# Layer transition of a two-layer attention kernel: the inverse norms of tile 16 move ahead of two GELUs, with two more activation-table changes

## The chip, the cores and the metric

One core of one Trainium2 chip. The metric is the device time of one execution, in microseconds, median over runs. TensorE is called PE, VectorE DVE, ScalarE ACT, GpSimd POOL and SyncE SP, as in the profile. Each engine works through its own program in order; the programs meet only at semaphores.

## The reference, cut to what matters

The input is 2048 tokens of 128 values. It is layer-normalised and goes through two branches, whose results are added to it: a small patch attention (done before the first layer loop here), and two layers of this:

```python
def _layer(x, wqkv, qs, ksc, wo, lg, lb, w1, b1, w2, b2):
    h = shift_token(x)                      # second half of the channels comes from the token before
    q, k, v = split(h @ wqkv, 3)            # 8 heads of 64
    q = l2norm(q) * qs;  k = l2norm(k) * ksc
    q, k = rotary_xpos(q, k)
    o = local_attention(q, k, v)            # windows of 64 tokens, each sees itself and the one before
    x = x + o @ wo
    h = layernorm(shift_token(x)) * lg + lb
    a, g = split(h @ w1 + b1, 2)            # 2 x 341
    return x + (a * gelu(g)) @ w2 + b2
```

All in float32.

## The kernel before, in words

The 2048 tokens are 16 tiles of 128 for the attention and 4 spans of 512 for the feed-forward. A tile number n runs over both layers: tiles 0 to 15 are layer 0, tiles 16 to 31 are layer 1. Five hand-written programs, one for each engine, run `step(t)` for t = -1 to 14 of a layer, and behind it the layer's last tile interleaved with the feed-forward. The order within each program is fixed by the order of the calls.

One tile's attention goes through these steps:

- PE `project_qk(n)` puts q and k into PSUM banks 0 and 1 (six 128x512 matmuls, L166 to L168), and counts `qk_ready`. It waits for `sq_done` of the tile before, since both use the same banks.
- DVE `rotate(n)` multiplies the projection by the cosine and the sine table (L1384, two instructions). ACT `norms(n)` squares it (L1153), and waits for both rotations (`rot_done`).
- DVE `sum_squares(n)` sums the squares for each head (L1374) and applies a floor (L1377, `ssc`). ACT `inverse_norms(n)` makes 1/norm of it as exp(-0.5 ln) (L1157 `lnss`, L1160 `rnorm`). 
- POOL `sum_rotated(n)` adds the rotated halves (L641), `scale_rotated(n)` multiplies by `rnorm` (L649).
- PE `turn(n)` transposes q and k (L844). ACT `take_q` and `take_k` (L1186, L1193) copy them to SBUF and count `qkt_evac`. PE `scores(n)` waits for both copies (L859 for the mask, L865).
- DVE `maxima` (L1438), ACT `exps` (L1204), POOL `normalize` (L655), PE `turn_probs` (L879), `weigh_values` (L896), `project_out` (L905) follow. PE `project_v(n)` puts v into bank 2; ACT `take_v` (L1181) copies it out.

The feed-forward works on span j in three parts c of the 341 hidden columns: PE `gates(j, c)` (L166 to L168), ACT `gelu(j, c)` (L1276), DVE `hidden(j, c)` (L1553, counts `hh_done`), PE `feed_out(j)` (L817, L820), DVE `add_out(j)` (L1418, counts `x2_done`). `gates` uses banks 3 and 4 or, every second time, 6 and 7; banks 6 and 7 are also those that `turn` writes.

ACT holds one table set at a time. Logarithm and exponential need "natural_log_exp_and_others", GELU needs "gelu_and_others"; squares and copies run with either. `preload_act_table_set` puts a table load (ACT_TABLE_LOAD) at its place in ACT's program.

In the transition from layer 0 to layer 1 the last feed-forward parts and the first two tiles of layer 1 are interleaved. The order of calls there:

- ACT: `gelu(3,0)`, `norms(16)`, `gelu(3,1)`, `gelu(3,2)`, table load, `inverse_norms(16)`, `norms(17)`; then the layer's loop: `take_q(16)`, `take_k(16)`, `take_v(16)`, `inverse_norms(17)`, `exps(16)`, ...
- DVE: `hidden(3,0)`, `sum_squares(16)`, `hidden(3,1)`, `hidden(3,2)`, `rotate(17)` twice, `add_out(2)`; then `sum_squares(17)`, `maxima(16)`, ...
- PE: `gates(3,0..2)`, `project_qk(17)`, `feed_out(2)`; then, in the loop, the wait for `hh_done`, `project_v(16)`, `turn(16)`, `scores(16)`, `project_qk(18)`, `project_v(17)`, `feed_out(3)`, `turn(17)`, ...
- POOL: `sum_rotated(16)`, `scale_rotated(16)`, `sum_rotated(17)`, `scale_rotated(17)`, `normalize(16)`, ...
- SP: `shift_next(2)` waits for `add_out(2)`; behind it on the queue are the transfer of k's last window (`pass_k_on(16)`) and those of v.

Of the kernel before, what the change touches and what calls it, by code (L numbers as in the profile page):

```python
# [114 lines left out]
def after(eng, sem, count):  # L115

    if not isinstance(count, int) or count > 0:
        eng.wait_ge(sem, count)
# [13 lines left out]
def there(t, count=TILES):  # L132

    return not isinstance(t, int) or 0 <= t < count
# [21 lines left out]
def span_of(n):  # L156

    return n % TILES // (TILES // SPANS)


def matmul3(pe, out, stationary, moving, start=True, stop=True):

    (s_hi, s_lo), (m_hi, m_lo) = stationary, moving
    pe.matmul(out, s_hi, m_hi, start=start, stop=False)  # L166
    pe.matmul(out, s_hi, m_lo, start=False, stop=False)  # L167
    return pe.matmul(out, s_lo, m_hi, start=False, stop=stop)  # L168
# [7 lines left out]
def build(nc, x, a_wqkv_t, a_wout_t, wqkv, q_scale, k_scale, wo, w1, w2, vectors_d,  # L176
          cos_d, sin_d, small_d, masks_d, out):
    ctx = ExitStack()
    with ctx:
# [245 lines left out]
        def gelu_of(j, c):  # L425

            return (gelu_early if j < 2 else gelu_late)[(3 * j + c) % 2]
# [259 lines left out]
        def _(pe):  # L687
# [10 lines left out]
            def input_tile(n):  # L698
                at = n % TILES * P
                return h_hi[:, at:at + P], h_lo[:, at:at + P]  # L700

            def project_qk(layer, n):
                if layer == 0:
                    pe.wait_ge(h_split, span_of(n) + 1)
                elif span_of(n) < SPANS // 2:
                    pe.wait_ge(h_split, SPANS + span_of(n) + 1)
                else:
                    pe.wait_ge(h_late_split, span_of(n) + 1 - SPANS // 2)
                after(pe, sq_done, n)
                for part in range(2):  # L710
                    span = slice(part * INNER, (part + 1) * INNER)
                    mm = matmul3(pe, qk_ps[:, span], input_tile(n),
                                 (wqkv_hi[:, layer, span], wqkv_lo[:, layer, span]))
                mm.then_inc(qk_ready, 1)
# [116 lines left out]
            for layer in range(LAYERS):  # L831
                def project_v(n):
                    after(pe, v_evac, n)
                    span = slice(2 * INNER, 3 * INNER)
                    matmul3(pe, v_ps, input_tile(n),
                            (wqkv_hi[:, layer, span], wqkv_lo[:, layer, span])).then_inc(v_ready, 1)

                def turn(n, part, first):

                    after(pe, pt_evac[part], n if first else n - 1)  # L840
                    after(pe, rot_scaled, 2 * n + (part + 1))
                    for c in range(CHUNKS):
                        at = part * INNER + c * P
                        mm = pe.transpose(turn_ps[:, at:at + P], qkn[:, at:at + P], ident)  # L844
                    mm.then_inc(qkt_ready, 1)

                def scores(n, parity):
                    after(pe, qkt_evac, copied(n) + 2)
                    if n % TILES > 0:
                        after(pe, k_passed[(n - 1) % 2], 16 * passed(n - 1))  # L850
                    if n == 0:
                        pe.wait_ge(a_out_done, 1)
                    for g in range(2):
                        after(pe, probs_done, 2 * n)
                    for w in range(2):
                        mask = first_mask if n % TILES == 0 and w == 0 else usual_mask
                        for g in range(2):
                            rows = slice(64 * g, 64 * g + 64)
                            pe.matmul(s_ps[g][w * WINDOW:(w + 1) * WINDOW, :], ident_bf[rows, rows], mask[rows, :],  # L859
                                      start=True, stop=False, skip_group_check=True)  # L860
                    for c in range(CHUNKS):
                        for w in range(2):
                            for g in range(2):
                                rows = slice(64 * g, 64 * g + 64)
                                mm = pe.matmul(s_ps[g][w * WINDOW:(w + 1) * WINDOW, c * P:(c + 1) * P],  # L865
                                               q_t[rows, c, w * WINDOW:(w + 1) * WINDOW],
                                               k_t[parity][rows, c, w * WINDOW:w * WINDOW + P],
                                               start=False, stop=True, skip_group_check=True)
                                if c == CHUNKS - 1 and w == 1:
                                    mm.then_inc(s_ready, 1)  # L870
# [31 lines left out]
                def project_out(n):  # L902
                    after(pe, ot_evac, n + 1)
                    for c in range(CHUNKS):
                        mm = pe.matmul(y_ps[:, 0:P], wo_s[:, layer, c, :], o_t[:, c * P:(c + 1) * P],  # L905
                                       start=(c == 0), stop=(c == CHUNKS - 1))
                    mm.then_inc(y_ready, 1)
# [16 lines left out]
                def variance(j):  # L924
                    jj = SPANS * layer + j
                    pe.wait_ge(ln_sq_done, jj + 1)
                    after(pe, ln_log_done, jj)
                    pe.matmul(var_ps, mean_w, ln_sq[j], start=True, stop=True).then_inc(var_ready, 1)  # L928

                def step(t, parity):  # L930
                    n = t + layer * TILES
                    if there(t):
                        scores(n, parity)
                    if there(t - 2):
                        project_out(n - 2)
                    if t == TILES - 2:
                        variance(0)
                    if there(t + 2) and t != -1:

                        project_qk(layer, n + 2)  # L940
                    if layer > 0 and t == -1:
                        pe.wait_ge(hh_done, 3 * SPANS * layer)
                    if there(t + 1):
                        project_v(n + 1)
                    if layer > 0 and t == 0:

                        feed_out(layer - 1, SPANS - 1)
                    if there(t + 1):
                        turn(n + 1, 0, t == -1)
                        turn(n + 1, 1, t == -1)  # L950
                    if there(t - 1):
                        weigh_values(n - 1, 1 - parity)
                    if there(t):
                        turn_probs(n, 0, False)
                        turn_probs(n, 1, False)
                    if t == TILES - 3:
                        centered(0)
                    if t == TILES - 2:
                        centered(1)
# [54 lines left out]
                last = TILES * (layer + 1) - 1  # L1014
# [53 lines left out]
        def _(act):  # L1068
# [80 lines left out]
            def norms(n):  # L1149
                after(act, qk_ready, n + 1)  # L1150
                after(act, rot_done, 2 * n + 2)
                after(act, ss_done, 2 * n)
                act.activation(sq[:], qk_ps, ACT.Square).then_inc(sq_done, 1)  # L1153

            def inverse_norms(n):
                after(act, ss_done, 2 * n + 2)
                act.activation(lnss[:], ssc[:], ACT.Ln, scale=LN_SHIFT).then_inc(lnss_done, 1)  # L1157
                after(act, lnss_done, n + 1)
                after(act, rot_scaled, 2 * n)
                act.activation(rnorm[:], lnss[:], ACT.Exp, scale=-0.5, bias=eps_s[:, 1:2]).then_inc(rnorm_done, 1)  # L1160
# [16 lines left out]
            for layer in range(LAYERS):  # L1177
# [92 lines left out]
                def gelu(j, c):  # L1270
                    pp = 3 * (SPANS * layer + j) + c
                    size = HID_PARTS[c][1]
                    pair = (3 * j + c) % 2
                    act.wait_ge(gate_ready, pp + 1)
                    after(act, hh_done, pp - 1)
                    act.activation(gelu_of(j, c)[0:size, :], gate_ps[pair][0:size, :], ACT.Gelu,  # L1276
                                   bias=b1_s[0:size, layer, 1, c:c + 1]).then_inc(gelu_done, 1)

                last = TILES * (layer + 1) - 1
# [29 lines left out]
                gelu(3, 0)  # L1309
                if layer < LAYERS - 1:  # L1310
                    norms(last + 1)
                gelu(3, 1)
                gelu(3, 2)
                if layer < LAYERS - 1:
                    act.preload_act_table_set("natural_log_exp_and_others")
                    inverse_norms(last + 1)
                    norms(last + 2)

        @block.vector
# [331 lines left out]
```

## Time and profile before

| what | value |
|---|---|
| median of 3 runs | 378.66 us |
| lowest and highest of them | 377.42, 380.39 us |
| the profiled execution | 379.34 us, of which the span of the program's instructions is 377.5 us |
| busy: PE, DVE, ACT, POOL | 344.2, 268.9, 285.3, 250.5 us |
| mean granted TensorE clock | 0.991 of full speed |
| table loads on ACT | 8, each 1283 ns |

The busy times are sums over the whole span. All times of rows count from the start of the span. The trace's matmuls overlap: a group's duration runs to the end of its last matmul, and the next may begin before that.

### The profile page before, as it was taken

What the parts mean: (1) busy time and instruction counts of PE and PEld (TensorE: products, weight loads), DVE (VectorE), ACT (ScalarE), POOL (GpSimd) and SP (SyncE); (2) the same over time, 40 slices, a digit from 0 to 9 for tenths busy, and PEclk for the clock granted to TensorE, in tenths of its full rate; (3) what the DMA queues carried; (4) which work ended last, traced back from release to release, by engine and by line L of the source; (5) the groups of instructions that cost most, each with busy time, mean ns of one, the idle gap of its engine ahead of it and who ended that gap; (6) DMA issues with size and microseconds to landing.
All of it is one profiled execution on the core that took longest, in us unless ns stands there. A gap on an engine that the chain in (4) does not pass through costs nothing. (4 is left out here: it accounts for less than half of the span.)

```text
span 377.5 us, 10808 instructions
## 1 busy us (share of the span) xinstructions
PE 344.2 (91%) x4015; PEld 264.3 (70%) x4015; DVE 268.9 (71%) x474; ACT 285.3 (76%) x881; POOL 250.5 (66%) x242
## 2 busy tenths in 40 slices
PE   1758779999999999998998989999999999999996
PEld 0557557888888888667565667778888887666565
DVE  4636677878887888657868767878887887565544
ACT  2746378998999899888635689989899989886321
POOL 2999479999989999821015778788989898320000
PEclk9999899999999999999999999999999999999999
DMA  6986032222232222270020322232223222200011
GB/s 201 372 158 184 5 126 56 65 68 55 65 71 66 51 64 65 65 259 16 9 56 0 71 69 67 52 76 58 56 61 79 58 65 61 55 7 16 20 36 56
DMA packets 35954, 28.68 MB, mean 76 GB/s; under 512 B 19221, under 2 KB 29375, under 8 KB 35391
## 3 DMA queue, kind: packets, MB, share of 16 engines
q1 hardware_dynamic: 35615, 27.54, 27.8%
q8 instruction: 32, 0.52, 0.6%
q10 hardware_dynamic: 288, 0.46, 0.4%
q14 instruction: 19, 0.16, 0.1%
HBM read 9.64 MB, written 1.05 MB: 28 GB/s over the span
## 5 line engine op out<-in xcount | busy, mean ns | idle before, releaser
L1204 ACT ACTIVATE probs<-ps,neg_max 128x128 f32<-128x128 f32 x256 | 90.1, 376 | 6.2 <-DVE neg_max L1438 5.4
L641 POOL TENSOR_TENSOR qkn<-work 128x512 f32<-128x512 f32 x64 | 80.6, 1281 | 12.3 <-DVE work L1384 9.2
L655 POOL TENSOR_TENSOR probs_n<-probs,row_inv 128x512 f32<-128x512 f32 x64 | 66.9, 1045 | 21.8 <-DVE row_inv L1443 19.9
L649 POOL TENSOR_TENSOR qkn<-qkn,rnorm 128x512 f32<-128x512 f32 x64 | 65.6, 1046 | 17.0 <-ACT rnorm L1160 16.5
L1204 ACT ACTIVATION_READ_ACCUMULATOR probs<-ps,neg_max 128x1 f32 x256 | 55.1, 215 | 0.0
L1153 ACT ACTIVATE work<-ps 128x1024 f32<-128x1024 f32 x32 | 32.8, 1026 | 18.2 <-issue 12.3
L1374 DVE TENSOR_REDUCE ss_pair<-work 128x16 f32<-128x1024 f32 x32 | 39.0, 1220 | 8.2 <-ACT work L1153 6.2
L166 PE MATMUL ps<-wqkv_hi,h_hi 128*128 128x512 f32 x96 | 42.5, 442 | 1.6 <-ACT work L1153 1.6
L1438 DVE TENSOR_REDUCE neg_max<-ps 128x4 f32<-128x512 f32 x64 | 41.0, 682 | 3.3 <-PE ps L865 3.3
L1384 DVE TENSOR_TENSOR work<-ps,cos_w 128x1024 f32<-128x1024 f32 x32 | 38.7, 1210 | 2.3 <-PE ps L168 2.3
L1384 DVE TENSOR_TENSOR work<-ps,sin_w 128x1024 f32<-128x1024 f32 x32 | 38.7, 1210 | 0.0
L879 PE MATMUL ps<-small,probs_n 128*128 128x128 f32 x256 | 36.7, 281 | 2.0 <-ACT q_t L1186 1.4
L168 PE MATMUL ps<-wqkv_hi,h_lo 128*128 128x512 f32 x96 | 38.4, 400 | 0.0
L167 PE MATMUL ps<-wqkv_lo,h_hi 128*128 128x512 f32 x96 | 38.3, 399 | 0.0
L844 PE MATMUL ps<-small,qkn 128*128 128x128 f32 x256 | 35.9, 276 | 2.5 <-POOL qkn L649 2.5
L905 PE MATMUL ps<-o_t,wo_s 128*128 128x128 f32 x256 | 36.7, 286 | 1.4 <-ACT o_t L1217 1.4
L844 PEld LDWEIGHTS ps<-small,qkn 128*128 128x128 f32 x256 | 29.2, 141 | 11.3 <-issue 3.3
L905 PEld LDWEIGHTS ps<-o_t,wo_s 128*128 128x128 f32 x256 | 31.3, 191 | 8.0 <-issue 6.4
L865 PE MATMUL ps<-k_t,q_t 64*64 64x128 f32 x1024 | 33.4, 269 | 0.0
L1443 DVE RECIPROCAL row_inv<-row_sum 128x4 f32<-128x4 f32 x64 | 11.4, 178 | 30.7 <-ACT probs L1204 28.1
L896 PE MATMUL ps<-probs_t,v_off 128*64 128x64 f32 x512 | 33.1, 228 | 0.0
L1449 DVE COPY probs_t<-ps 128x512 f32<-128x512 f32 x32 | 22.1, 692 | 15.3 <-PE ps L879 15.3
(156 smaller groups left out, 731.3 us busy)
## 6 DMA issues: line engine op xcount, KB each, us to landing
v_off<-v_tok SPq DMA_DIRECT2D x64, 128.0 KB, 2.3
k_t<-k_t SPq DMA_DIRECT2D x30, 128.0 KB, 2.3
cos_w<-in_cos_t SPq DMA_DIRECT2D x2, 1024.0 KB, 7.8
sin_w<-in_sin_t SPq DMA_DIRECT2D x2, 1024.0 KB, 10.7
x<-xin SPq DMA_DIRECT2D x16, 128.0 KB, 2.4
x_shift<-x SPq DMA_DIRECT2D x64, 32.0 KB, 1.8
x_raw<-in_x SPq DMA_DIRECT2D x4, 256.0 KB, 4.6
x_shift<-in_wqkv SPq DMA_DIRECT2D x1, 768.0 KB, 8.6
```

The lines of the kernel that those rows point to most:

```text
L166: pe.matmul(out, s_hi, m_hi, start=start, stop=False)
L167: pe.matmul(out, s_hi, m_lo, start=False, stop=False)
L168: return pe.matmul(out, s_lo, m_hi, start=False, stop=stop)
L641: pool.tensor_tensor(to, first, second[:, :, ::-1, :], ALU.add).then_inc(rot_summed, 1)
L649: pool.tensor_tensor(of, of, rnorm[:, part * HEADS:(part + 1) * HEADS].unsqueeze(2) .broadcast_to([P, HEADS, DH]), ALU.mult).then_inc(rot_ ...
L655: pool.tensor_tensor(probs_n[:, 4 * g:4 * g + 4, :], probs[:, 4 * g:4 * g + 4, :], row_inv[:, 4 * g:4 * g + 4].unsqueeze(2).broadcast_to([ ...
L844: mm = pe.transpose(turn_ps[:, at:at + P], qkn[:, at:at + P], ident)
L905: mm = pe.matmul(y_ps[:, 0:P], wo_s[:, layer, c, :], o_t[:, c * P:(c + 1) * P], start=(c == 0), stop=(c == CHUNKS - 1))
L1204: e = act.activation(probs[:, k, :], s_ps[g][:, cw * P:(cw + 1) * P], ACT.Exp, bias=neg_max[:, k:k + 1], accum_out=row_sum[:, k:k + 1])
L1374: dve.reduce_sum(ss, sq[:].rearrange("p (h d) -> p h d", d=DH), AX.X).then_inc(ss_done, 1)
L1384: dve.tensor_tensor(to[:].rearrange("p (a h d) -> p a h d", a=2, d=DH), qk_ps.rearrange("p (a h d) -> p a h d", a=2, d=DH), table[:, t, :, ...
L1438: dve.tensor_reduce(neg_max[:, 4 * g:4 * g + 4], s_ps[g].rearrange("p (c k) -> p c k", c=4), AX.X, ALU.max, negate=True).then_inc(max_done, 1)
```

## The change

On PE, the wait for `hh_done` at the head of layer 1 moves behind `project_v(16)` and so stands right before `turn(16)`. On ACT, `inverse_norms(16)` moves from behind `gelu(3,2)` to behind `norms(16)`, between two new table loads; the load behind `gelu(3,2)` stays, so that there are three loads where there was one.

```diff
                         project_qk(layer, n + 2)
+                    if there(t + 1):
+                        project_v(n + 1)
                     if layer > 0 and t == -1:
                         pe.wait_ge(hh_done, 3 * SPANS * layer)
-                    if there(t + 1):
-                        project_v(n + 1)
                     if layer > 0 and t == 0:
                         feed_out(layer - 1, SPANS - 1)
...
                 gelu(3, 0)
                 if layer < LAYERS - 1:
                     norms(last + 1)
+                    act.preload_act_table_set("natural_log_exp_and_others")
+                    inverse_norms(last + 1)
+                    act.preload_act_table_set("gelu_and_others")
                 gelu(3, 1)
                 gelu(3, 2)
                 if layer < LAYERS - 1:
                     act.preload_act_table_set("natural_log_exp_and_others")
-                    inverse_norms(last + 1)
                     norms(last + 2)
```

## Rows read from the trace of the kernel before

**Rows 1.** The chain that ended last: start us, us, engine and line.

```profile
257.69 1.03 ACT work L1153
...
265.15 1.03 ACT work L1153
```

**Rows 2.** Timeline of ACT in the transition: start us, us, instruction, [idle before, releaser].

```profile
202.12 1.02 ACT L1153 ACTIVATE work<-ps 128x1024 f32<-128x1024 f32 x1 [2.40 <-DVE work L1384]
203.04 1.36 ACT L1276 ACTIVATE v_off<-ps,vectors 128x512 f32<-128x512 f32 x2
204.42 1.28 ACT L1315 ACT_TABLE_LOAD   x1
205.72 0.22 ACT L1157 ACTIVATE lnss<-ssc 128x16 f32<-128x16 f32 x1
205.97 0.31 ACT L1160 ACTIVATE rnorm<-lnss,eps_s 128x16 f32<-128x16 f32 x1
208.29 1.03 ACT L1153 ACTIVATE work<-ps 128x1024 f32<-128x1024 f32 x1 [2.02 <-DVE work L1384]
209.51 0.59 ACT L1186 COPY q_t<-ps 128x512 f32<-128x512 f32 x1 [0.19 <-PE ps L844]
210.00 0.59 ACT L1193 COPY k_t<-ps 128x512 f32<-128x512 f32 x1
```

**Rows 3.** Timeline of DVE in the transition.

```profile
203.18 1.22 DVE L1374 TENSOR_REDUCE ss_pair<-work 128x16 f32<-128x1024 f32 x1 [0.48 <-ACT work L1153]
204.43 0.19 DVE L1377 TENSOR_REDUCE ssc<-ss_pair 128x16 f32<-128x32 f32 x1
204.54 1.40 DVE L1553 SCALAR_TENSOR_TENSOR xn_tok<-ps,vectors,v_off 128x512 f32<-128x512 f32 x2
205.87 1.21 DVE L1384 TENSOR_TENSOR work<-ps,cos_w 128x1024 f32<-128x1024 f32 x1
207.00 1.21 DVE L1384 TENSOR_TENSOR work<-ps,sin_w 128x1024 f32<-128x1024 f32 x1
```

**Rows 4.** Timeline of PE in the transition.

```profile
202.75 0.46 PE L166 MATMUL ps<-hn_hi,w_hi 128*85 128x512 f32 x1 [1.26 <-DVE xn_tok L1553]
...
208.88 1.03 PE L844 MATMUL ps<-small,qkn 128*128 128x128 f32 x8
210.64 0.41 PE L859 MATMUL ps<-masks 64*64 64x512 bf16 x4 [0.73 <-ACT k_t L1193]
...
216.62 1.04 PE L844 MATMUL ps<-small,qkn 128*128 128x128 f32 x8
```

**Rows 5.** Timeline of POOL in the transition.

```profile
206.35 2.04 POOL L649 TENSOR_TENSOR qkn<-qkn,rnorm 128x512 f32<-128x512 f32 x2 [1.68 <-ACT rnorm L1160]
```

**Rows 6.** Timeline of ACT around an earlier table load.

```profile
184.26 0.69 ACT L1276 ACTIVATE q_t<-ps,vectors 128x512 f32<-128x512 f32 x1
184.97 1.28 ACT L1298 ACT_TABLE_LOAD   x1
186.26 0.69 ACT L1233 ACTIVATE work<-ps,eps_s 128x512 f32<-128x512 f32 x1
```

**Rows 7.** Timeline of PE, the two places before which its clock falls.

```profile
26.15 0.42 PE L743 MATMUL ps<-work 32*32 32x80 f32 x26 [3.53 <-issue]
...
43.70 0.76 PE L166 MATMUL ps<-wqkv_hi,h_hi 128*128 128x512 f32 x1 [1.58 <-ACT work L1153]
```

**Rows 8.** Windows: stretch, length, busy of PE, PEld, DVE, ACT, POOL, PE's granted clock, DMA share, GB/s.

```profile
26.00:28.00 2.00, 1.85 (x33) 1.66 (x34) 1.22 (x4) 0.39 (x1) 2.00 (x2) 0.63 0.15 44
28.00:30.00 2.00, 2.00 (x11) 1.76 (x9) 0.23 (x1) 1.57 (x4) 2.00 (x2) 0.51 0.00 0
...
42.00:44.00 2.00, 0.42 (x3) 0.34 (x2) 1.31 (x4) 1.02 (x1) 1.40 (x2) 0.90 0.00 0
44.00:46.00 2.00, 2.00 (x6) 1.52 (x6) 1.39 (x3) 0.53 (x2) 1.42 (x2) 0.50 0.00 0
46.00:48.00 2.00, 2.00 (x11) 1.62 (x10) 1.37 (x2) 0.00 (x0) 1.74 (x2) 0.75 0.00 0
...
200.00:204.00 4.00, 2.74 (x12) 1.73 (x13) 3.52 (x4) 1.88 (x3) 1.88 (x2) 1.00 0.00 0
```

## The prediction

> **What bounds the kernel now.** I read the page's busy shares first (PE is the busiest, but that is a mean over stages), then the chain that ended last, then the timelines of ACT, DVE, PE and POOL between 198 and 220 us, engine beside engine, because the change touches only the transition between the layers; last the windows with PE's granted clock. In the chain the reader is to see that layer 1 is a serial machine: the same instruction of one tile and the next stand 7.46 us apart [rows 1], with ACT and DVE handing over to each other. Nothing in it waits for a clock on the wall, so what is lost before its first tile is lost at the end, microsecond for microsecond, unless something later was waiting anyway.
>
> The entry into layer 1 is therefore what counts. Read it backwards. `scores(16)` starts at 210.64 and had waited 0.73 us for ACT's copy of k [rows 4]. That copy (210.00) stands right behind the copy of q (209.51), and this behind `norms(17)`, 208.29 to 209.32 [rows 2]; q's copy waited only 0.19 us more, for PE's `turn(16)`. `norms(17)` had waited 2.02 us for DVE's second rotation of tile 17, which ran 207.00 to 208.21; the first ran from 205.87, right behind the two `hidden` of 204.54 to 205.94 [rows 3]. So two things end together here: the line gelu(3,1), gelu(3,2), hidden, rotate(17), norms(17), take_q, and the line rnorm(16), scale, turn(16), take_q. From `scores(16)` on PE is fed without a gap: it reaches `turn(17)` at 216.62, 5.98 us later [rows 4], with only matmuls in between.
>
> **The change, part by part.**
>
> *Inverse norms earlier, a gain for POOL.* Now ACT goes from `norms(16)`, which ends at 203.14, into a load. The load begins 0.02 us behind the instruction before it and lasts 1.28 us, and the next instruction starts 0.01 us behind it [rows 6]; that makes 203.16 to 204.44. `lnss` must also wait for `ssc`, which ends at 204.62 [rows 3]: about 204.65 instead of 205.72. `rnorm` starts 0.25 us later and lasts 0.31 us [rows 2], so it ends at 205.21 instead of 206.28. POOL was waiting for it, and scaled from 206.35 to 208.39 [rows 5]; this can now be done by 207.3. But `turn(16)` began at 208.88 with no idle time before it [rows 4]: PE had come straight from `feed_out(2)` and `project_v(16)`, which this does not move. The gain of 1.07 us ends in PE's queue; worth zero.
>
> *GELUs later, a loss for DVE.* Behind `rnorm` comes the second load, 205.23 to 206.51. gelu(3,1) starts at 206.52 instead of 203.04; the two take 1.36 us [rows 2], to 207.88. The delay of 3.48 us is two loads, the two small activations, and the wait for `ssc`. Of it DVE gives something back: it had been busy with `sum_squares(16)` until 204.62 and could not have started `hidden(3,1)` before 204.54 anyway. Now the first `hidden` starts 0.07 us behind its GELU (my estimate of a handover; `norms(17)` starts 0.08 us behind the rotation [rows 2, 3]), 207.28, and the second ends at 208.70 instead of 205.94. rotate(17) shifts from 205.87 to 208.62 and its second part (1.13 us later, 1.21 us long [rows 3]) ends at 210.96. `norms(17)`: 211.04 instead of 208.29. The third load, 207.9 to 209.2, lies in ACT's wait for this rotation (2.02 us idle at that place before [rows 2]); worth zero.
>
> *What is late next.* The copy of q is queued behind `norms(17)` on ACT. Where ACT goes on without idle time, the next instruction starts 0.92 us behind a 128x1024 square (202.12 and 203.04) [rows 2], so at 211.96; the copy of k 0.49 us later, ending at 213.04; `scores(16)` 0.05 us behind that, 213.08 to 213.09 instead of 210.64. The shift is +2.44 us. All behind it shifts alike: the maxima, the exponentials, `project_qk(18)`, `feed_out(3)`, `turn(17)`. `add_out(2)` stands behind the rotations on DVE and shifts by up to 2.7 us, with it the two transfers of `shift_next(2)` on SP; the transfers behind them wait for the copy of k, which is itself later by 2.44, and the shifted tokens are wanted only by tile 24. Worth zero. `sum_squares(17)` shifts by 2.7 and ends at about 213.5, before the maxima are ready (before: 211.99, now 214.4). Worth zero. Bounds for this term: 2.0 (the handovers gain and `turn(16)` had set part of take_q's start) to 2.8 (the shift of the GELUs' last `hidden`, 2.76, passed on whole).
>
> *The wait for hh_done behind project_v(16).* `hidden(3,2)` now ends at 208.70, so at the old place PE would stand about 0.9 us before `project_v(16)`. At the new place `project_v(16)` runs under it, and `turn(16)` at 208.88 finds the wait done. Behind the waiting instruction would be `turn(16)`, for whose result ACT has no time before 211.96. Either way worth zero in `scores(16)`, between 0 and -0.2. It has one effect: PE's idle time now lies in one piece. `turn(16)` ends at 209.91, `scores(16)` starts at 213.08: 3.17 us of nothing, where before it was 0.73 us.
>
> *The clock.* In this trace PE's granted clock fell to its lower level (1.2 instead of 2.4 GHz) twice, each time as PE came back from an idle stretch: of 3.53 us before 26.15, and of 1.58 us before 43.70, this one behind thin work [rows 7]. The stretches at the lower level add up from the windows: 2 x (0.37 + 0.49) / 0.5 = 3.4 us, and 2 x (0.10 + 0.50 + 0.25) / 0.5 = 3.4 us [rows 8]. An idle stretch of 1.26 us before 202.75, with full work on both sides, left it at 1.00 [rows 4, 8]. The new one of 3.17 us is near the 3.53 that fell, and far from the 1.26 that did not. Work at the lower level takes twice as long, so 3.4 us of it cost 1.7 us, if all of it falls on the line that decides. It would: from `scores(16)` to `turn(17)` PE has 5.98 us of gapless work. If the fall comes before PE returns, part of the 3.4 us passes idle: then 0.9. Bounds 0 and 1.7; I take 1.3.
>
> Sum: 2.44 + 1.3 = +3.74 us. Against the profiled execution that is 379.34 + 3.74 = 383.08; it lay 0.68 above the median of the runs, so for the median 378.66 + 3.74 = 382.4 us.
>
> The Trainium skill (ScalarE: Activation LUTs, "Rules for kernel authors") speaks against this change: do all of one set before switching. The trace agrees that each switch is a real instruction of 1283 ns. The same page ("What ACT_TABLE_LOAD costs") gives 2.66 us for each switch, with a drain of 1.38 us behind the load. The trace has no such gap: 0.01 us to the next instruction. By the page's figure the shift would be 2.8 us larger, 5.2 instead of 2.44, an estimate from that page.
>
> **The rivals.**
>
> 1. *No fall of the clock.* Everything else as above: +2.44, 381.1 us. For it: PE works at full load until 209.91, and a fall followed idle stretches twice only, both in a part with thin work. Against it: the length of the gap. Chance 0.23.
>
> 2. *Not slower: the delay disappears in slack, and the earlier rnorm is what passes on.* Its place is ACT's copy of q: if `turn(16)` had been held by POOL (scaled at 208.39, turned at 208.88) and `norms(17)` were not in front of the copy, the chain would gain up to 208.88 - 208.39 = 0.5 us, and 378.2 to 378.7 would come out. It decides from the point at which gelu(3,1)'s delay is under the slack of the line behind it; that slack is 0.19 us [rows 2], against a delay of over 2. Chance 0.07.
>
> 3. *Each switch costs a drain in this place.* Then the extra loads cost 1.28 us more each by the only price that a row has (a second load's length), 2.5 in all: +5.0, and with an idle stretch of 5.7 us the clock falls surely, +1.5: 385.2 us. Against it: rows 6, and the row of 204.42 with `lnss` at 205.72 [rows 2], both without a gap. The page named above is the source of the idea. Chance 0.05.
>
> **How the numbers follow.** Forecast with the clock's fall: 0.65, its own range 381.6 to 383.2 (2.0 + 0.9 to 2.8 + 1.7 above 378.66). The runs of before differ by 3 us among each other, so a median of a few carries some 0.5 to 1. The range 380.0 to 383.9 holds the forecast and most of rival 1. About 1% (3.8 us) is what a measurement of this kernel can tell from no change; the forecast stands on this line, 382.45. Slower by over 1%: half of 0.65, plus 0.05, is 0.38. Faster by over 1%: 0.02. Within: 0.60.
>
> **What the changed profile would show.** `rnorm` of tile 16 ends near 205.2 and POOL scales by 207.3; three loads of 1283 ns, the last one inside ACT's idle time; gelu(3,1) near 206.5; `rotate(17)` near 208.6; `scores(16)` near 213.1, waiting for ACT's copy of k, with about 3.2 us idle before; then, in the windows from 212 to 218, a clock under 1.00 and `turn(17)` more than 5.98 us behind `scores(16)`. Later tiles stay 7.46 us apart. The prediction is wrong if `scores(16)` does not move by 2.0 to 2.8 us, if a gap stands behind a load, if the shift grows or shrinks between tile 16 and the end, or if the clock stays at 1.00.

## The result

The changed kernel takes 381.64 us (median of 12 executions, 380.13 to 383.78), the kernel before 378.55 us (median of 12 beside them, 376.61 to 380.39). The ratio is 1.0093, 95% interval 1.0068 to 1.0119: slower by 0.9%, some 3.5 us by the ratio and 3.1 us by the medians; the forecast was 382.4 us, 3.74 us more than before. Here and below a few executions of 395 us and more, which a disturbance had lengthened, and one of 383.06 us of the kernel with one GELU ahead are left out of what is compared.

The profiled execution of the changed kernel took 382.21 us, with a span of 380.4 us.

The transition in the changed kernel, timeline of ACT (the answer to [rows 2]):

```profile
201.05 1.03 ACT L1153 ACTIVATE work<-ps 128x1024 f32<-128x1024 f32 x1 [2.42 <-DVE work L1386]
202.09 1.28 ACT L1312 ACT_TABLE_LOAD   x1
203.58 0.22 ACT L1157 ACTIVATE lnss<-ssc 128x16 f32<-128x16 f32 x1 [0.21 <-DVE ssc L1379]
203.83 0.31 ACT L1160 ACTIVATE rnorm<-lnss,eps_s 128x16 f32<-128x16 f32 x1
204.16 1.28 ACT L1314 ACT_TABLE_LOAD   x1
205.45 1.26 ACT L1276 ACTIVATE v_off<-ps,vectors 128x512 f32<-128x512 f32 x2
206.73 1.28 ACT L1318 ACT_TABLE_LOAD   x1
209.93 1.02 ACT L1153 ACTIVATE work<-ps 128x1024 f32<-128x1024 f32 x1 [1.91 <-issue]
210.85 0.58 ACT L1186 COPY q_t<-ps 128x512 f32<-128x512 f32 x1
211.31 0.60 ACT L1193 COPY k_t<-ps 128x512 f32<-128x512 f32 x1
```

The profile puts the idle time before `norms(17)` (209.93) down to "issue", that is to nothing that it shows. The instruction starts 0.09 us behind the end of the second rotation of tile 17 (208.63 + 1.21 = 209.84, below), as it did before the change (0.08 us), so the rotation is read as what it waited for.

Timeline of DVE (as [rows 3]):

```profile
206.18 1.41 DVE L1555 SCALAR_TENSOR_TENSOR xn_tok<-ps,vectors,v_off 128x512 f32<-128x512 f32 x2 [2.63 <-ACT v_off L1276]
207.50 1.21 DVE L1386 TENSOR_TENSOR work<-ps,cos_w 128x1024 f32<-128x1024 f32 x1
208.63 1.21 DVE L1386 TENSOR_TENSOR work<-ps,sin_w 128x1024 f32<-128x1024 f32 x1
```

Timeline of PE (as [rows 4]); the last row is `turn(17)`:

```profile
207.80 1.03 PE L844 MATMUL ps<-small,qkn 128*128 128x128 f32 x8
211.97 0.41 PE L859 MATMUL ps<-masks 64*64 64x512 bf16 x4 [3.13 <-ACT k_t L1193]
...
213.72 0.63 PE L167 MATMUL ps<-wqkv_lo,h_hi 128*128 128x512 f32 x1
214.15 0.63 PE L168 MATMUL ps<-wqkv_hi,h_lo 128*128 128x512 f32 x1
...
219.51 1.04 PE L844 MATMUL ps<-small,qkn 128*128 128x128 f32 x8
```

Windows of the changed kernel (columns as in [rows 8], the granted clock is the third from the end):

```profile
206.00:210.00 4.00, 2.83 (x14) 1.69 (x12) 3.83 (x5) 2.07 (x4) 0.29 (x2) 1.00 0.00 0
210.00:214.00 4.00, 2.03 (x38) 1.70 (x39) 2.60 (x5) 2.93 (x6) 3.38 (x3) 0.91 0.45 104
214.00:218.00 4.00, 4.00 (x11) 2.82 (x11) 2.68 (x6) 2.90 (x16) 2.69 (x4) 0.67 0.28 64
218.00:222.00 4.00, 3.67 (x24) 2.23 (x26) 0.97 (x2) 1.85 (x3) 2.27 (x3) 1.00 0.00 0
```

Read the two executions from four points: the start of `norms(16)`, that of `scores(16)`, that of `turn(17)`, and the end of the span. The distances between them say where the time came from; the absolute times don't, because `norms(16)` itself starts 1.07 us earlier in the changed kernel's execution.

| from | to | before | changed | difference |
|---|---|---|---|---|
| start of the span | norms(16) | 202.12 | 201.05 | -1.07 |
| norms(16) | scores(16) | 8.52 | 10.92 | +2.40 |
| scores(16) | turn(17) | 5.98 | 7.54 | +1.56 |
| turn(17) | end | 160.88 | 160.89 | +0.01 |
| span | | 377.5 | 380.4 | +2.9 |

The spans are given to 0.1 us, so the last distance is known to about 0.1 us.

So the transition costs 3.96 us, in two pieces: 2.40 until `scores(16)`, and 1.56 behind it, where the windows have the lower clock for 2 x (0.09 + 0.33) x 4 = 3.4 us and the projection's matmuls stand 0.43 us apart (213.72, 214.15). The lower clock begins at 214.00 - 2 x 0.09 x 4 = 213.3, 1.3 us behind the start of `scores(16)`, so all of it meets work. Nothing is added or given back in the 161 us behind: the squares of later tiles still stand 7.46 us apart (253.13, 260.59).

The -1.07 us has nothing to do with the change. It arises near 26 us. There PE waits before one matmul (L743) for nothing that the profile shows ("issue"), and the clock may or may not fall behind that wait. In the profile before, it waited 3.53 us and the clock fell [rows 7, 8]; in the changed kernel's, it waited 1.70 us at that place and the clock stayed at 1.00:

```profile
26.34 0.42 PE L743 MATMUL ps<-work 32*32 32x80 f32 x26 [1.70 <-issue]
```

The length of the wait itself is not what differs at the end: the two waits end at 26.15 and 26.34, because PE had come to the shorter one 2.0 us later. From there to the projection near 43 us it takes 17.55 us in the profile before (43.70) and 16.24 in the changed kernel's (42.58). So the fall of the clock near 26 us made the kernel before lose 1.3 us in this execution.

Ten profiles are read here. In the nine whose kernels are the same up to the transition, `norms(16)` starts anywhere from 199.77 to 203.05 us, in no order by kernel. A difference of two spans is therefore uncertain by a microsecond or more, while the distances inside the transition repeat to 0.02 us at full clock, and to 0.04 us where the clock fell.

### The profile page after: what moved, and what is told of

Same layout as the page of the kernel before. It is cut to its first block and busy times, and to the rows that moved or that the text cites. A ratio compares the mean times of both kernels' runs of the same rounds, so it can differ in the third digit from the quotient of the medians.

```text
span 380.4 us, 10809 instructions
## 1 busy us (share of the span) xinstructions
PE 346.4 (91%) x4015; PEld 265.7 (70%) x4015; DVE 269.0 (71%) x474; ACT 287.9 (76%) x883; POOL 250.5 (66%) x242
```

## The experiments

Theory: ACT's line (loads, GELUs, `hidden`, `rotate(17)`, `norms(17)`, copies) makes `scores(16)` 2.4 us late; the idle stretch of PE that this opens lets the clock fall in most executions, which costs PE up to 1.7 us more. Rivals: the moved wait costs; each load costs a drain; the clock is a coincidence.

**The wait alone.** PE's part of the change on the kernel before:

```diff
+                    if there(t + 1):
+                        project_v(n + 1)
                     if layer > 0 and t == -1:
                         pe.wait_ge(hh_done, 3 * SPANS * layer)
-                    if there(t + 1):
-                        project_v(n + 1)
```

> Only the wait on PE is moved behind project_v(16). Theory: hidden(3,2) is long done when PE comes to either place, so nothing moves: 0 us, scores(16) 8.5 us behind the start of norms(16), idle time of 0.7 us before it, clock at 1.00 there. Rival (the move itself costs or gains, because turn(16) now waits): more than 0.5 us either way.

Measured: ratio 1.0014 (0.9982 to 1.0046). `norms(16)` starts at 203.05; timeline of PE:

```profile
209.79 1.03 PE L844 MATMUL ps<-small,qkn 128*128 128x128 f32 x8
211.55 0.41 PE L859 MATMUL ps<-masks 64*64 64x512 bf16 x4 [0.73 <-ACT k_t L1193]
```

8.50 us from `norms(16)` to `scores(16)`, 5.98 to `turn(17)` (217.53). The wait alone moves nothing in the transition: the interval of the ratio would hide 1 us, these distances would not.

**The tables alone.** The changed kernel with the wait back in front of `project_v(16)` (the diff above, reversed).

> Only ACT's part of the change; PE's wait stays in front of project_v(16). Theory: scores(16) comes as late as in the changed kernel (10.9 us behind the start of norms(16), +2.4 us), since ACT's line decides it. PE's idle time before it is cut into about 0.9 us before project_v(16) and 2.3 us before scores(16), so the clock may fall in fewer executions: median +2.4 to +3.7 us. Rival (the long single wait on PE is what costs): +1 us or less.

Measured: ratio 1.0066 (1.0036 to 1.0097). Timeline of PE:

```profile
206.42 0.50 PE L166 MATMUL ps<-wqkv_hi,h_hi 128*128 128x512 f32 x1 [0.38 <-DVE xn_tok L1555]
207.22 1.04 PE L844 MATMUL ps<-small,qkn 128*128 128x128 f32 x8
210.76 0.41 PE L859 MATMUL ps<-masks 64*64 64x512 bf16 x4 [2.50 <-ACT k_t L1193]
...
218.26 1.04 PE L844 MATMUL ps<-small,qkn 128*128 128x128 f32 x8
```

`norms(16)` starts at 199.84, so the distance to `scores(16)` is 10.92 us, as in the changed kernel. ACT's part is the whole of the first piece. The idle time is in two parts, 0.38 and 2.50 us (0.9 and 2.3 expected); `project_v(16)` starts 6.58 us behind `norms(16)` instead of 5.66 (207.78 - 202.12), 0.92 us later. In this profile the clock fell all the same: `turn(17)` comes 7.50 us behind `scores(16)`.

**The gap filled.** The changed kernel, with work for PE in the idle stretch:

```diff
                         turn(n + 1, 1, t == -1)
+                    if layer > 0 and t == -1:
+                        for _ in range(12):
+                            pe.matmul(s_ps[0], ident_bf, usual_mask, start=True, stop=True,
+                                      skip_group_check=True)
```

> The changed kernel, with twelve matmuls of the mask (128x128 by 128x512, bf16) written to a free bank between turn(16) and scores(16), so that PE works through most of its 3.1 us of idle time; their result is overwritten by scores(16). Theory: scores(16) stands where it stood, the clock stays at 1.00 there, turn(17) is 6.0 us behind scores(16) instead of 7.5, and the kernel is 2.4 us slower than before, about 1 us faster than the changed kernel's median. Rival (the clock has another cause, or does not matter): +3 us or more as in the changed kernel; or, if the matmuls get in the way, scores(16) is later.

Measured: ratio 1.0046 (1.0023 to 1.0070). Timeline of PE, and windows:

```profile
209.55 2.54 PE L953 MATMUL ps<-masks 128*128 128x512 bf16 x11
212.63 0.41 PE L859 MATMUL ps<-masks 64*64 64x512 bf16 x4 [0.54 <-ACT k_t L1197]
...
218.61 1.04 PE L844 MATMUL ps<-small,qkn 128*128 128x128 f32 x8
```

```profile
208.00:212.00 4.00, 3.95 (x22) 2.27 (x21) 3.52 (x5) 2.09 (x4) 1.36 (x2) 1.00 0.00 0
212.00:216.00 4.00, 3.46 (x46) 2.77 (x46) 2.34 (x4) 2.89 (x13) 3.19 (x3) 1.00 0.59 134
```

`norms(16)` starts at 201.72: 10.91 us to `scores(16)`, then 5.98 to `turn(17)`, and the clock is at 1.00 throughout. The first piece is untouched, the second is gone, and PE's idle stretch is down to 0.54 us. (L953 is the line of the added matmuls, of which the trace has 11.)

**Loads under cover.** Two more loads where ACT waits anyway, on the kernel before:

```diff
                     inverse_norms(last + 1)
+                    act.preload_act_table_set("gelu_and_others")
+                    act.preload_act_table_set("natural_log_exp_and_others")
                     norms(last + 2)
```

> The kernel before with two more table loads where ACT waits anyway, between inverse_norms(16) and norms(17) (2.02 us idle there). Theory: two loads of 1.28 us fill the idle time and hold up norms(17) by 0.5 us, of which 0.2 is slack before the copy of q: +0.3 us. Rival (each switch costs a drain too, 2.66 us): norms(17) 3.3 us later, +3 us.

Measured: ratio 0.9995 (0.9965 to 1.0025). Timeline of ACT, and the row of `scores(16)` on PE:

```profile
199.77 1.02 ACT L1153 ACTIVATE work<-ps 128x1024 f32<-128x1024 f32 x1 [2.41 <-DVE work L1386]
...
203.93 1.28 ACT L1317 ACT_TABLE_LOAD   x1
205.22 1.28 ACT L1318 ACT_TABLE_LOAD   x1
206.51 1.02 ACT L1153 ACTIVATE work<-ps 128x1024 f32<-128x1024 f32 x1
```

```profile
208.55 0.41 PE L859 MATMUL ps<-masks 64*64 64x512 bf16 x4 [1.00 <-ACT k_t L1193]
```

`norms(17)` starts 6.74 us behind `norms(16)` instead of 6.17 [rows 2], `scores(16)` 8.78 instead of 8.52: two loads more cost 0.26 us on this line. Load, load and the next instruction stand 1.29 us apart; there is no drain. The expectation was 0.3 us. What the loads cost is their 1.28 us each, less the idle time that they fall into, and less the slack of what stands behind them.

**One GELU ahead.** The changed kernel with gelu(3,1) moved into ACT's wait in front of `norms(16)`:

```diff
                 if layer < LAYERS - 1:
+                    gelu(3, 1)
                     norms(last + 1)
                     act.preload_act_table_set("natural_log_exp_and_others")
                     inverse_norms(last + 1)
                     act.preload_act_table_set("gelu_and_others")
-                gelu(3, 1)
+                else:
+                    gelu(3, 1)
                 gelu(3, 2)
```

> The changed kernel with gelu(3,1) moved ahead of norms(16), into ACT's wait of 2.4 us for the rotation; only gelu(3,2) stands behind the two new loads. Theory: hidden(3,1) runs before gelu(3,2) is there, the second hidden ends 0.7 us earlier, and so do rotate(17) and scores(16): +1.7 us against before instead of +2.4, PE's idle time 2.5 us, the clock falls less often. Rival (the delay comes from the loads as such, not from the GELUs behind them): as the changed kernel.

Measured: ratio 1.0043 (1.0007 to 1.0079). `norms(16)` starts at 201.92; timeline of PE:

```profile
212.17 0.41 PE L859 MATMUL ps<-masks 64*64 64x512 bf16 x4 [2.47 <-ACT k_t L1193]
...
218.17 1.04 PE L844 MATMUL ps<-small,qkn 128*128 128x128 f32 x8
```

10.25 us to `scores(16)`, +1.73 against before: 0.67 us less than the change; one GELU takes 0.68 us. What is lost depends on what stands behind the loads. In this profile the clock did not fall behind the idle stretch of 2.47 us (6.00 us to `turn(17)`), where with the tables alone it fell behind 2.50 us. The two are not quite alike, since there 0.38 us of idle time lay some 2 us in front of the longer stretch. That the clock would fall less often was expected; over all executions this kernel is 1.3 us longer at the lower clock than the kernel before beside it, the changed one 2.2, which is no clear difference.

**The head filled, twice.** The kernel before with two matmuls in the wait near 42 us:

```diff
             turn_patch_out(0)
+            for _ in range(2):
+                pe.matmul(bank(3)[:, 0:3 * DIM], ident, a_wqkv_s[:], start=True, stop=True)
             project_qk(0, 1)
```

> The kernel before with two matmuls (128x128 by 128x384, float32, into a bank that is free there) ahead of project_qk(0, 1), where PE waits 1.58 us near 42 us and its clock has just fallen in the profile; their result is not used. Theory: the clock stays at 1.00 there, the six projection matmuls behind it run at 0.23 us spacing instead of 0.43, worth up to 1.2 to 1.7 us less if PE decides there. Rival (PE has slack there, or the clock falls for another reason): no change.

> The kernel before with the two matmuls at 42 us again: if they save a fall of the clock in most executions, 0.5 to 1.5 us less than before; the first measurement gave 0.6 us less with an interval across zero.

Measured: ratios 0.9983 (0.9955 to 1.0011) and 0.9987 (0.9962 to 1.0013); only the first one's profile is read. In it, the matmuls behind the filled wait (of which 0.28 us is left) run at full clock:

```profile
41.44 0.47 PE L166 MATMUL ps<-wqkv_hi,h_hi 128*128 128x512 f32 x1 [0.28 <-ACT work L1155]
41.75 0.39 PE L167 MATMUL ps<-wqkv_lo,h_hi 128*128 128x512 f32 x1
41.98 0.40 PE L168 MATMUL ps<-wqkv_hi,h_lo 128*128 128x512 f32 x1
```

Both intervals reach across 1, so a gain is not shown. The means of all executions (below) differ by 0.45 us with a standard error of 0.26, while the time at the lower clock goes down by 2.7 us, half of which would be 1.4. The filled wait does save falls of the clock, but less than expected comes of it.

The profiles show why. Behind these matmuls come `turn(0)` and `scores(0)`. The rows of `scores(0)` in the changed kernel's profile, where the clock fell at 42.58, in that of the loads under cover, where it did not fall (41.69), and in the filled one's (41.44), there with `turn(0)`:

```profile
48.42 0.41 PE L859 MATMUL ps<-masks 64*64 64x512 bf16 x4 [0.73 <-ACT k_t L1193]
```

```profile
47.12 0.41 PE L859 MATMUL ps<-masks 64*64 64x512 bf16 x4 [0.67 <-ACT k_t L1193]
```

```profile
44.53 0.66 PE L846 MATMUL ps<-small,qkn 128*128 128x128 f32 x4 [0.43 <-POOL qkn L649]
45.53 0.66 PE L846 MATMUL ps<-small,qkn 128*128 128x128 f32 x4 [0.34 <-POOL qkn L649]
46.86 0.41 PE L861 MATMUL ps<-masks 64*64 64x512 bf16 x4 [0.68 <-ACT k_t L1195]
```

From the first matmul behind the wait to `scores(0)` it is 5.43 and 5.42 us in the two profiles without a fall, and 5.61 to 5.85 us in the eight with one. A fall costs only 0.2 to 0.4 us here. Without it PE waits for POOL in `turn(0)`, 0.43 and 0.34 us; in the changed kernel's profile `turn(0)` follows the slower matmuls without idle time (46.66). The rest of the loss is that slack.

**Changed and filled side by side.** Both once more, unedited, on one chip.

> The changed kernel once more, unedited, so that its executions stand beside those of the filled one on the same chip. If the clock falls in the transition in most executions, its mean time at the lower clock is 2 to 3.4 us above that of the kernel before and it is +3 to +3.9 us; if the fall in the profile was an exception, +2.4 us.

> The filled kernel of the earlier experiment again, beside the changed one on the same chip: 0.7 to 1.5 us less than the changed kernel if the clock is behind that part, the same if it is not. Its time at the lower clock should be that of the kernel before.

Measured: 1.0094 (1.0062 to 1.0127) for the changed kernel, 1.0071 (1.0043 to 1.0099) for the filled one; by medians 381.45 and 380.70 us. The means differ by 0.87 us with a standard error of 0.60: in the expected range of 0.7 to 1.5, and by itself not clear of no difference. The changed kernel's profile repeats both pieces (`norms(16)` at 202.59):

```profile
213.51 0.41 PE L859 MATMUL ps<-masks 64*64 64x512 bf16 x4 [3.14 <-ACT k_t L1193]
...
221.03 1.04 PE L844 MATMUL ps<-small,qkn 128*128 128x128 f32 x8
```

and the filled one's again has 10.92 and 5.98 us (201.23, 212.15, 218.13).

**All executions together.** Every execution comes with its mean granted clock. As the lower level is half, 2 x (1 - clock) x span is its time at the lower level. The clock is given to 0.001, so one execution's value is known to 0.4 us. Means over the executions of the same kernel:

| kernel | executions | time, us (standard error) | at the lower clock, us |
|---|---|---|---|
| before | 79 | 378.08 (0.15) | 4.5 |
| changed | 20 | 381.73 (0.27) | 7.2 |
| changed, gap filled | 21 | 380.39 (0.20) | 4.0 |
| tables only | 12 | 380.65 (0.33) | 5.7 |
| one GELU ahead | 11 | 380.15 (0.45) | 6.1 |
| head filled | 22 | 377.63 (0.21) | 1.8 |

Changed minus before is 3.65 us (0.31), filled minus before 2.31 (0.25), changed minus filled 1.34 (0.34). These means mix chips and times, and the 12 executions of the kernel before beside the first result are not among them, since their clocks are not on record. Against the kernel before that ran beside it, each mean says: changed 3.28 (0.48) and 3.48 (0.55), filled 2.20 (0.34) and 2.62 (0.41), tables only 2.73 (0.41).

The changed kernel is at the lower clock 2.7 us longer than before, with a standard error of 0.5; a fall lasts 3.4 us. If nothing else differs, that is a fall in the transition in about 8 of 10 executions, an estimate. In its time at the lower clock the filled kernel is back where the kernel before is (4.0 and 4.5 us), and half of the 3.2 us between changed and filled is 1.6 us, which the 1.34 answers to.

## Why the prediction was right

*What bounds the kernel.* The loss at the entry of layer 1 arrives at the end unchanged: 160.9 us behind `turn(17)` before and after the change, and 160.8 to 160.9 in the eight profiles of the experiments.

*The inverse norms.* `rnorm` ended 3.09 us behind the start of `norms(16)`, as worked out (205.21 - 202.12), and the gain went into PE's queue, as was said: `turn(16)` stands 6.75 us behind `norms(16)` (207.80 - 201.05), in the kernel before 6.76.

*The GELUs' delay and what is late next.* Foreseen 3.48 us for gelu(3,1), measured 3.48 (205.45 - 201.05 against 203.04 - 202.12). Foreseen +2.44 us for `scores(16)`, measured +2.40 in four profiles and +2.39 in a fifth. The chain through `hidden`, `rotate(17)` and `norms(17)` and the queued copies is right in each step; the experiment with one GELU ahead moved exactly this term.

*The wait.* Worth zero by itself: shown by the wait alone. That it makes the idle stretch one piece holds too (3.13 us, against 0.38 and 2.50). Whether the single piece makes the clock fall more often is not shown: the kernel with the tables alone loses 2.73 us (0.41) against the kernel before beside it, the changed one 3.28 (0.48) and 3.48 (0.55). In the one profile of the tables alone the clock fell too.

*The clock.* Foreseen 1.3 us, with 1.7 if the fall met only work. It did meet only work: in the three profiles in which it fell here, the lower clock began 1.2 to 1.3 us behind the start of `scores(16)`, and cost 1.56, 1.54 and 1.52 us. These are less than 1.7, because work at the lower level did not take twice as long, as the sum had it: the projection's matmuls stand 0.43 us apart instead of 0.23 (in the profile before 212.19, 212.42), 1.85 times as far, and 3.4 us at that rate lose 1.56. The mean of the executions, 1.34, holds those without a fall. Filling the gap took away this piece and nothing else. The 1.3 us of the sum was taken between its bounds without a working of its own, so that it lies within 0.3 us of both is partly luck.

*The rivals.* No fall of the clock (+2.44) is what the filled kernel gives (+2.31, and 5.98 us to `turn(17)` in both of its profiles), and by the estimate above about 2 of 10 of the changed kernel's executions. The delay did not disappear in slack. The drain is ruled out by the loads under cover. The Trainium skill (ScalarE: Activation LUTs, "What ACT_TABLE_LOAD costs") gives 2.66 us for a switch; here a load takes 1283 ns and the next instruction follows at once, so the measurement decides. The rule of the Trainium skill (ScalarE: Activation LUTs, "Rules for kernel authors") to finish one set before switching held here, for a reason of order: the GELUs wait behind the loads and the inverse norms.

The chances stood at 0.60 for within 1% and 0.38 for slower by more; the ratio of 1.0093 lies just inside, and its interval on both sides of the line.

## What to carry to other kernels

Price a table load not by its own length but by what is queued behind it: two loads in ACT's idle time cost 0.26 us, two in front of two GELUs, with the inverse norms between them, 2.40 us. When an edit opens an idle stretch on TensorE, add what the clock may cost behind it, and ask who decides there: a fall cost 1.5 to 1.6 us in the transition, where PE goes on without a gap, and 0.2 to 0.4 us near 43 us, where PE at full clock would wait for POOL. Compare profiles by distances between fixed points around the edit; here the start of the transition alone wandered by 3.3 us.

## What the runs showed of the hardware

Not expected: whether the clock falls is no fixed property of the kernel. Of the 79 executions of the kernel before, 8 were never at the lower clock, 34 for 3.7 to 3.8 us and 25 for 6.8 us. The same wait shows it too: 1.57 us near 42 us, behind the same program, brought the clock down in the profile of the changed kernel (matmuls of 0.75 us) and not in that of the loads under cover (0.47 us):

```profile
42.58 0.75 PE L166 MATMUL ps<-wqkv_hi,h_hi 128*128 128x512 f32 x1 [1.57 <-ACT work L1153]
```

```profile
41.69 0.47 PE L166 MATMUL ps<-wqkv_hi,h_hi 128*128 128x512 f32 x1 [1.57 <-ACT work L1153]
```

The wait of PE near 25 us is the other source of spread. Just before the same matmul it was 1.11 (twice), 1.59, 1.70 and 2.24 us in the five profiles in which the clock stayed at 1.00 behind it, and 2.54, 2.80, 3.25, 3.53 and 4.02 us in the five in which it fell. From that matmul to the projection near 42 us it takes 15.96 to 16.24 us without the fall and 17.30 to 17.55 with it, so a fall costs 1.1 to 1.6 us there. The profile shows nothing that PE waits for at this place; what sets the length was not tried.
